# A graph network kernel on one core: the first layer norm and its two halves move from GpSimd to ACT and DVE

## The chip, the cores and the metric

The kernel runs on one core of a Trainium2 chip. The metric is the device time in microseconds; lower is better. The engines are named as in the profile: PE (TensorE, matmuls), DVE (VectorE), ACT (ScalarE), POOL (GpSimd) and SP (SyncE, which here only issues transfers).

## The reference

3125 nodes with 128 features, 103125 edges sorted by destination, four edge types. Cut to what matters:

```python
h = maximum(layernorm(x), 0)
x = x + L0(h)      # two SAGE layers: mean over the neighbours, two projections, norm; a batch norm between
h = maximum(layernorm(x), 0)
x = x + L1(h)      # three steps of a gated graph network with four edge types, then a gate
```

The first line is what the change is about: the layer norm of the input, cut at zero. The kernel feeds it to matmuls as two 16-bit numbers, a high half and a low half (the rest).

## The kernel before

**The build.** The kernel first turns the edge list into a dense count matrix, one tile of 128 target nodes after another (Q = 25 tiles, j = 0 to 24). For each tile, DVE writes one-hot operands (`tile_hots(j)`: eight instructions on L1024, five on L1030, seven on L1036). PE multiplies them in eight groups of eight small matmuls (`build(j)`, L390) into four pairs of PSUM banks. ACT copies each group's counts by type out of PSUM (`evict(j)`, L694) into one of two staging tiles `d_blk`. The counts over all types are a second copy of the same banks: ACT makes it for every fourth group (L692), DVE for the other six (`all_out`, L1003), one by one between its own instructions for tile j+1. Each of these copies by DVE first waits for ACT's copy of the same group. PE refills a pair of banks when both copies of it are made.

**SP's queue.** SP stores each finished tile to DRAM (`store(j)`, L265, 1.6 MB). Since there are two staging tiles, `evict(j)` waits until the store of tile j-2 has landed. Between the stores of tiles 7 and 8 SP does something else in the same queue: it writes the inverse degrees to DRAM (L271), waits for them, reads them back spread over all partitions (L275), and then issues `store(8)`.

**The first norm.** GpSimd waits for two semaphores of DVE (`slots_free`, which says that the memory of the edge slots, `rows`, is free, and `shift_made`), then computes `x * rstd + shift` in 25 instructions (L332), cuts at zero (L335), writes the high halves (L337) and the low halves (L339). Both halves lie in `d_xr`, which held x; `d_rows` holds the norm in 32 bits. PE's first pass over the finished matrix (L511 with the high halves, L512 with the low ones) waits for all three.

**After the build** come 14 passes of PE over the matrix for the two SAGE layers (L511, L512), the type biases (L526), and three steps of 25 tiles (L551 and the small matmuls after it), which take most of the time.

Of the kernel before, what the change touches and what calls it, by code (L numbers as in the profile page):

```python
# [13 lines left out]
Q = -(-N // P)  # L14
# [14 lines left out]
ALU = mybir.AluOpType  # L29
ACT = mybir.ActivationFunctionType  # L30
# [66 lines left out]
def dense_kernel(nc, x, src_r, dst_r, typ_r, weights, biases, b_et, consts, out, redo):  # L97


    with ExitStack() as ctx:  # L100
        def sb(name, shape, dt=F32):
# [7 lines left out]
        xr = sb("xr", [P, Q, D])  # L109
        rows = sb("rows", [P, Q, D])  # L110
        flat_x, flat_rows = (a[:, :, :].rearrange("p q f -> p (q f)") for a in (xr, rows))
        w = sb("w", [P, NW, P])
        bias = sb("bias", [P, NBIAS])
# [7 lines left out]
        rstd = sb("rstd", [P, Q])  # L121
# [89 lines left out]
            slots_mine slots_as_f kt_psum kt_copied slots_free inv_made inv_written inv_read atl_made bet_zero  # L211
            bet_in c4_psum c4_copied oh_ready ps_ready typed_out all_out tile_stored0 tile_stored1 dve_step pool_step
            ln_var ln_std shift_made rows_ready hi_ready lo_ready x_clear x_back sm_psum mean_ready sg_psum sg_sq
# [101 lines left out]
        def _(pool):  # L315
# [12 lines left out]

            pool.wait_ge(s["slots_free"], 1)
            pool.wait_ge(s["shift_made"], 1)  # L330
            for q in range(Q):
                ins = pool.tensor_scalar(rows[:, q, :], xr[:, q, :], rstd[:, q:q + 1], shift[:, q:q + 1], ALU.mult, ALU.add)  # L332
            ins.then_inc(s["pool_step"], 1)
            pool.wait_ge(s["pool_step"], 1)
            pool.tensor_single_scalar(flat_rows, flat_rows, 0.0, ALU.max).then_inc(s["rows_ready"], 1)  # L335
            pool.wait_ge(s["rows_ready"], 1)
            pool.tensor_copy(half_flat(hi0), flat_rows).then_inc(s["hi_ready"], 1)  # L337
            pool.wait_ge(s["hi_ready"], 1)
            pool.tensor_tensor(half_flat(lo0), flat_rows, half_flat(hi0), ALU.subtract).then_inc(s["lo_ready"], 1)  # L339
            pool.wait_ge(s["sm_psum"], NS)  # L340
# [4 lines left out]
        def _(pe):  # L345
# [145 lines left out]

            pe.wait_ge(s["rows_ready"], 1)
            pe.wait_ge(s["hi_ready"], 1)
# [166 lines left out]
        def _(act):  # L660
# [40 lines left out]
            evict(2)  # L701
            take_slots(2)
            for j in range(3, Q):
                evict(j)

            four = lambda g: (4 * (g % NS), 4 * (g % NS) + SIZES[g % NS] // P)
# [138 lines left out]
        def _(dve):  # L845
# [223 lines left out]
            for j in range(4, Q):  # L1069
                tile_hots(j)  # L1070
            for g in range((Q - 1) * TG8, GROUPS):
                if not act_takes(g):
                    all_out(Q - 1, g)
# [796 lines left out]
```

## Time and profile before

| what | us |
|---|---|
| median of three runs | 1574.39 (1573.98 to 1575.67) |
| the profiled execution, its own time | 1574.92 |
| its span, first to last instruction | 1573.1 |
| start to `tile_hots(4)` | 113.23 |
| the build from there to PE's first pass | 217.17 (113.23 to 330.40) |
| the passes of the two SAGE layers and the type biases | 218.94 (330.40 to 549.34) |
| the three steps, the gate and the output | 1023.76 |

The 1.8 us between the span and the execution's own time lie outside the span. PE is busy 86% of the whole span; but that is an average over stages: in the build it is DVE that is busy nearly all the time. The rows below are told by these stages: a row of the timeline gives start, duration, engine, line, operation, written and read names, how many instructions were merged, and in brackets for how long the engine idled before it and for what.

### The profile page before, as it was taken

How to read it: one execution, taken by the hardware profiler on the slowest of the kernel's cores; microseconds unless marked ns; L12 is line 12 of the kernel's file. 1: busy time of each engine (PE TensorE's matmuls, PEld its weight loads, DVE VectorE, ACT ScalarE, POOL GpSimd, SP SyncE). 2: the span in 40 equal slices, each digit the busy share in tenths (PEclk: the TensorE clock that was granted, in tenths of full speed). 3: DMA queues.
4: the chain of work that ended last, by engine and by line, in shares of the span. 5: the costliest groups of instructions: out<-in, count | busy, mean ns of one | idle time of the engine just before them, and what ended most of it. 6: DMA issues, size and time to landing. Idle time of an engine off the chain costs nothing.

```text
span 1573.1 us, 21351 instructions
## 1 busy us (share of the span) xinstructions
PE 1355.0 (86%) x8007; PEld 801.5 (51%) x8007; DVE 615.0 (39%) x1683; ACT 379.5 (24%) x761; POOL 70.9 (5%) x61
## 2 busy tenths in 40 slices
PE   1244656689999699999999899999998999999996
PEld 1233545554444365555555555555555555555553
DVE  5899979948676411111111211111112111111113
ACT  0344667732213411111111111111112111111111
POOL 3418000000000000000000000000000000000000
PEclk9855867789999699999999999999999999999997
DMA  6122554430100143333331333333332333333301
GB/s 211 55 84 89 178 236 191 187 126 1 41 1 0 47 192 124 125 125 126 122 125 58 125 125 125 125 125 125 125 125 88 135 126 125 122 124 127 122 31 42
DMA packets 25712, 176.46 MB, mean 112 GB/s; under 512 B 5883, under 2 KB 9250, under 8 KB 12738
## 3 DMA queue, kind: packets, MB, share of 16 engines
q1 hardware_dynamic: 24834, 175.01, 29.1%
q0 software_dynamic: 832, 0.85, 0.3%
q8 instruction: 27, 0.44, 0.1%
q14 instruction: 19, 0.16, 0.0%
HBM read 129.92 MB, written 45.93 MB: 112 GB/s over the span
## 4 chain that ended last, share of the span: by engine, by line
PE 75%; DVE 19%; DMA 2%; ACT 2%; SPq 1%; issue 1%; DVEq 0%; ACTq 0%
PE banks L551 51%; DVE d_work L1024 6%; DVE d_work L1030 4%; PE banks L566 4%; PE banks L511 4%; PE banks L512 4%; PE banks L574 2%; PE banks L575 2%; DVE d_wide L1003 2%; DVE d_work L1036 1%; PE banks L577 1%; PE banks L576 1%; DMA d_inv_dram<-d_inv_any 1%; DMA adj<-d_blk 1%; PE banks L450 1%
## 5 line engine op out<-in xcount | busy, mean ns | idle before, releaser
L551 PE MATMUL banks<-d_wide,d_rows 128*128 128x512 fp8e4 (+1 forms) x3750 | 819.4, 376 | 0.9 <-ACT d_wide L762 0.9
L551 PEld LDWEIGHTS banks<-d_wide,d_rows 128*128 128x128 f16 x3750 | 369.1, 99 | 395.5 <-issue 1.1
L390 PE MATMUL banks<-d_work 128*128 128x125 fp8e5 x1568 | 147.7, 273 | 132.7 <-DVE d_wide L1003 79.9
L1219 DVE SCALAR_TENSOR_TENSOR d_work<-banks,d_bias,d_work 128x128 f32<-128x128 f32 (+1 forms) x75 | 26.1, 348 | 497.8 <-ACT d_work L820 497.8
L390 PEld LDWEIGHTS banks<-d_work 128*128 128x128 fp8e5 x1568 | 130.2, 126 | 150.7 <-issue 67.1
L694 ACT ACTIVATE d_blk<-banks 128x800 uint16<-128x800 f32 x196 | 159.4, 840 | 114.6 <-PE banks L390 100.6
L819 ACT ACTIVATE d_work<-banks,d_brz 128x128 f32<-128x128 f32 (+1 forms) x75 | 27.4, 365 | 533.8 <-PE banks L577 533.8
L1024 DVE SCALAR_TENSOR_TENSOR d_work<-d_wide 128x256 int32<-128x256 bf16 x200 | 113.4, 706 | 0.2
L1211 DVE SCALAR_TENSOR_TENSOR d_blk<-banks,d_blk 128x128 f32 x72 | 21.0, 292 | 236.3 <-ACT d_blk L808 236.3
L566 PE MATMUL banks<-d_wide,d_w 128*128 128x128 f32 (+1 forms) x600 | 80.5, 278 | 0.0
L808 ACT ACTIVATE d_blk<-banks 128x128 f32 x72 | 20.0, 277 | 248.5 <-PE banks L559 248.5
L1030 DVE SCALAR_TENSOR_TENSOR d_work<-d_wide 128x320 int32<-128x320 bf16 x125 | 79.5, 746 | 0.0
L566 PEld LDWEIGHTS banks<-d_wide,d_w 128*128 128x128 f32 x600 | 74.2, 194 | 5.7
L574 PE MATMUL banks<-d_work,d_w 128*128 128x128 f32 (+1 forms) x300 | 59.7, 282 | 5.4 <-DVE d_work L1217 5.4
L574 PEld LDWEIGHTS banks<-d_work,d_w 128*128 128x128 f32 x300 | 52.4, 196 | 16.5 <-DVE d_work L1217 6.1
L1003 DVE TENSOR_SCALAR d_wide<-banks 128x200 uint16<-128x200 f32 x147 | 55.7, 379 | 13.1 <-ACT d_blk L694 13.1
L511 PE MATMUL banks<-d_wide,d_blk 128*128 128x512 fp8e4 (+1 forms) x175 | 60.3, 359 | 0.5 <-DVE d_blk L1133 0.5
L512 PE MATMUL banks<-d_wide,d_blk 128*128 128x512 fp8e4 (+1 forms) x175 | 60.2, 360 | 0.0
L511 PE MATMUL banks<-d_wide,d_xr 128*128 128x512 fp8e4 (+1 forms) x175 | 58.7, 352 | 1.2 <-ACT d_blk L694 1.2
L575 PE MATMUL banks<-d_blk,d_w 128*128 (+2 forms) x300 | 59.5, 281 | 0.0
L512 PE MATMUL banks<-d_wide,d_xr 128*128 128x512 fp8e4 (+1 forms) x175 | 58.6, 352 | 0.0
L575 PEld LDWEIGHTS banks<-d_blk,d_w 128*128 128x128 f32 x300 | 47.0, 198 | 0.0
(194 smaller groups left out, 1007.6 us busy)
## 6 DMA issues: line engine op xcount, KB each, us to landing
d_wide<-adj SPq DMA_DIRECT2D x73, 1600.0 KB, 6.8
adj<-d_blk SPq DMA_DIRECT2D x25, 1600.0 KB, 5.3
shifted<-d_blk SPq DMA_DIRECT2D x8, 408.0 KB, 4.3
d_blk<-d_inv_dram SPq DMA_DIRECT2D x2, 1600.0 KB, 9.6
out<-d_xr SPq DMA_DIRECT2D x6, 256.0 KB
d_w<-weights SPq DMA_DIRECT2D x1, 1088.0 KB
d_blk<-dst_r SPq DMA_DIRECT2D x2, 408.0 KB, 4.4
d_rows<-shifted,d_row_at POOLq DMA_INDIRECT x26, 2.5
```

Source lines behind the costliest of these rows:

```text
L390: ins = pe.matmul(B[:, 2 * (g % 4) + i // 4, (i % 4) * HQ:(i % 4 + 1) * HQ], oh_low[:, buf, n, :], oh_high[:, buf, n, 0:HQ], start=True, s ...
L511: pe.matmul(got, high[:, q, :], edges, start=q == 0, stop=False)
L512: ins = pe.matmul(got, low[:, q, :], edges, start=False, stop=q == Q - 1)
L551: ins = pe.matmul(B[:, bank, 0:K * few], part[:, q, :], a4[:, q, :, 0:few], start=q == 0 and part is hi, stop=q == last_q and part is lo)
L566: ins = pe.matmul(B[:, 7, 0:few], w[:, WET + k, :], sums[bank][:, k * few:(k + 1) * few], start=k == 0, stop=k == K - 1)
L574: pe.matmul(B[:, 3, m * P:m * P + few], w[:, WIH + m, :], aT[:, 0:few], start=True, stop=False)
L575: pe.matmul(B[:, 3, m * P:m * P + few], w[:, WHH + m, :], hT[:, at], start=False, stop=True)
L694: act.activation(stage16[:, j % 2, :, at].rearrange("p x (h i) -> p x h i", h=2), made[:, 0:K * Q], ACT.Copy, scale=64.0).then_inc(s["type ...
L819: act.activation(rT[:, 0:few], B[:, 3, 0:few], ACT.Sigmoid, bias=brz[:, 0:1]).then_inc(s["sig_done"], 1)
L1003: dve.tensor_scalar(au16[:, j, :, at].rearrange("p q (h i) -> p q h i", h=2), made[:, K * Q:HQ], 64.0, None, ALU.mult).then_inc(s["all_out ...
L1024: dve.scalar_tensor_tensor(out=low_r[:, b, i], in0=lows[:, j], scalar=float(i), in1=bits(w_low, j).unsqueeze(1).to_broadcast([P, LREP, PAI ...
L1030: dve.scalar_tensor_tensor(out=q_r[:, b, i], in0=qs[:, j], scalar=float(i), in1=bits(w_typ, j).unsqueeze(1).to_broadcast([P, QREP, PAIRS]) ...
```

## The change

The five kinds of GpSimd instruction of the first norm go. ACT computes `max(x * rstd + shift, 0)` in one instruction per 128 columns (an activation with `Relu`, per-partition scale and bias, the form that L730 has for the second norm): five of them after the evictions of each of the tiles 4 to 8, so 25 in all. After the evictions of tile 9 it writes the high halves in one instruction over 3200 columns. DVE writes the low halves, also in one instruction over 3200 columns, after the one-hots of tile 11. The semaphore counts follow; PE's wait for the norm goes from 1 to 5.

```diff
@@ gpsimd
-            pool.wait_ge(s["slots_free"], 1)
-            pool.wait_ge(s["shift_made"], 1)
-            for q in range(Q):
-                ins = pool.tensor_scalar(rows[:, q, :], xr[:, q, :], rstd[:, q:q + 1], shift[:, q:q + 1], ALU.mult, ALU.add)
-            ins.then_inc(s["pool_step"], 1)
-            pool.wait_ge(s["pool_step"], 1)
-            pool.tensor_single_scalar(flat_rows, flat_rows, 0.0, ALU.max).then_inc(s["rows_ready"], 1)
-            pool.wait_ge(s["rows_ready"], 1)
-            pool.tensor_copy(half_flat(hi0), flat_rows).then_inc(s["hi_ready"], 1)
-            pool.wait_ge(s["hi_ready"], 1)
-            pool.tensor_tensor(half_flat(lo0), flat_rows, half_flat(hi0), ALU.subtract).then_inc(s["lo_ready"], 1)
             pool.wait_ge(s["sm_psum"], NS)
             pool.memset(xr[:, N // P, :], 0.0).then_inc(s["x_clear"], 1)
@@ tensor
-            pe.wait_ge(s["rows_ready"], 1)
+            pe.wait_ge(s["rows_ready"], 5)
             pe.wait_ge(s["hi_ready"], 1)
             pe.wait_ge(s["lo_ready"], 1)
@@ scalar
+            def first_rows(a, b):
+
+                for q in range(a, b):
+                    ins = act.activation(rows[:, q, :], xr[:, q, :], ACT.Relu, bias=shift[:, q:q + 1], scale=rstd[:, q:q + 1])
+                ins.then_inc(s["rows_ready"], 1)
+
             for j in range(3, Q):
                 evict(j)
+                if j == 4:
+                    act.wait_ge(s["slots_free"], 1)
+                    act.wait_ge(s["shift_made"], 1)
+                if 4 <= j < 9:
+                    first_rows((j - 4) * 5, (j - 3) * 5)
+                if j == 9:
+                    act.wait_ge(s["rows_ready"], 5)
+                    act.activation(half_flat(hi0), flat_rows, ACT.Copy).then_inc(s["hi_ready"], 1)
@@ vector
             for j in range(4, Q):
                 tile_hots(j)
+                if j == 11:
+                    dve.wait_ge(s["hi_ready"], 1)
+                    dve.tensor_tensor(half_flat(lo0), flat_rows, half_flat(hi0), ALU.subtract).then_inc(s["lo_ready"], 1)
```

In the rows of an order, a line is the source line in the kernel it belongs to (the changed kernel's lines differ by a few from those of before), and the names in brackets are the semaphores waited on.

ACT's queue before, from the last evictions of tile 6 into tile 7 (`d_blk` is the staging tile, `d_wide` the count matrix):

```order
L692 ACTIVATE d_wide<-banks 128x25x8 [waits d_ps_ready]
L694 ACTIVATE d_blk<-banks 128x100x8
L694 ACTIVATE d_blk<-banks 128x100x8 [waits d_ps_ready,d_tile_stored1]
L694 ACTIVATE d_blk<-banks 128x100x8 [waits d_ps_ready] x2
L692 ACTIVATE d_wide<-banks 128x25x8 [waits d_ps_ready]
```

Now, from the same place, with L683 for L694 and L681 for L692:

```order
L681 ACTIVATE d_wide<-banks 128x25x8 [waits d_ps_ready]
L683 ACTIVATE d_blk<-banks 128x100x8
L696 ACTIVATE d_rows<-d_xr,d_shift,d_rstd 128x128 x5
L683 ACTIVATE d_blk<-banks 128x100x8 [waits d_ps_ready,d_tile_stored1]
L683 ACTIVATE d_blk<-banks 128x100x8 [waits d_ps_ready] x2
```

Five instructions of the norm stand between the last eviction of one tile and the first of the next; the same piece stands after each of the tiles 4 to 8. At the boundary between tiles 9 and 10 the queue now reads:

```order
L681 ACTIVATE d_wide<-banks 128x25x8 [waits d_ps_ready]
L683 ACTIVATE d_blk<-banks 128x100x8
L708 ACTIVATE d_xr<-d_rows 128x3200 [waits d_rows_ready]
L683 ACTIVATE d_blk<-banks 128x100x8 [waits d_ps_ready,d_tile_stored0]
L683 ACTIVATE d_blk<-banks 128x100x8 [waits d_ps_ready] x2
```

The high halves come just ahead of the instruction that waits for the store of tile 8. On DVE, at the end of `tile_hots(11)`, the changed kernel has:

```order
L1040 SCALAR_TENSOR_TENSOR d_work<-d_wide 128x64 x3
L1007 TENSOR_SCALAR d_wide<-banks 128x25x8 [waits d_typed_out]
L1077 TENSOR_TENSOR d_xr<-d_rows,d_xr 128x3200 [waits d_hi_ready]
L1028 SCALAR_TENSOR_TENSOR d_work<-d_wide 128x4x64 [waits d_ps_ready]
L1028 SCALAR_TENSOR_TENSOR d_work<-d_wide 128x4x64 x5
```

The low halves stand between the last copy of tile 10's groups and the first one-hots of tile 12; before, nothing stood there. GpSimd's queue after its loads of the edge slots, before:

```order
L327 TENSOR_TENSOR d_blk<-d_blk 128x816 [waits d_edges_in,d_order_in]
L332 TENSOR_SCALAR d_rows<-d_xr,d_rstd,d_shift 128x128 [waits d_shift_made,d_slots_free]
L332 TENSOR_SCALAR d_rows<-d_xr,d_rstd,d_shift 128x128 x24
L335 TENSOR_SCALAR d_rows<-d_rows 128x3200 [waits d_pool_step]
L337 CAST d_xr<-d_rows 128x3200 [waits d_rows_ready]
L339 TENSOR_TENSOR d_xr<-d_rows,d_xr 128x3200 [waits d_hi_ready]
```

Of these only L327 is left in the changed kernel; the small memset on L341 follows it directly.

## Rows read from the trace of the kernel before

**Rows 1.** The chain that ended last, 100 to 345 us: shares of lines.

```profile
by line: DVE d_work L1024 34.1%; DVE d_work L1030 21.7%; DVE d_wide L1003 9.4%; DVE d_work L1036 7.6%; DMA d_inv_dram<-d_inv_any 5.9%; DMA adj<-d_blk 4.9%; PE banks L511 3.0%; PE banks L512 2.8%; ACT d_blk L694 2.3%; SPq L275 1.4%; DVE d_de
```

**Rows 2.** Busy time by stretches: tiles 4 and 5; 6; 7 to 10; 11; 12 to 23.

```profile
core 0: us, PE busy (x) PEld busy (x) DVE busy (x) ACT busy (x) POOL busy (x), PEclk, DMA share, GB/s
113.23:131.57 18.34, 10.37 (x98) 9.02 (x99) 18.34 (x52) 10.46 (x15) 18.34 (x21) 0.59 0.23 96
131.57:156.55 24.98, 7.19 (x66) 6.23 (x66) 24.98 (x27) 7.10 (x10) 19.00 (x4) 0.57 0.15 63
156.55:191.81 35.26, 22.77 (x258) 20.29 (x259) 35.26 (x106) 27.27 (x40) 0.00 (x0) 0.77 0.46 153
191.81:211.41 19.60, 5.76 (x66) 4.89 (x65) 8.97 (x27) 6.62 (x10) 0.00 (x0) 0.62 0.77 313
211.41:317.15 105.74, 67.54 (x769) 59.56 (x768) 105.74 (x314) 81.30 (x120) 0.00 (x0) 0.76 0.45 187
```

**Rows 3.** Timeline of GpSimd, the first norm.

```profile
111.38 21.26 POOL L332 TENSOR_SCALAR d_rows<-d_xr,d_rstd,d_shift 128x128 f32<-128x128 f32 x25 [50.17 <-DVEq L1061]
132.73 8.40 POOL L335 TENSOR_SCALAR d_rows<-d_rows 128x3200 f32<-128x3200 f32 x1
141.19 3.18 POOL L337 CAST d_xr<-d_rows 128x3200 f16<-128x3200 f32 x1
144.46 6.34 POOL L339 TENSOR_TENSOR d_xr<-d_rows,d_xr 128x3200 f16<-128x3200 f32 x1
```

**Rows 4.** DVE's L1024: ns min/median/max, in tiles 4 and 5, then three single long ones.

```profile
L1024 DVE SCALAR_TENSOR_TENSOR d_work<-d_wide x16: 578/602/761, 113.2 to 125.9; 128x256 int32<-128x256 bf16 x16
...
L1024 DVE SCALAR_TENSOR_TENSOR d_work<-d_wide x3: 608/659/8409, 132.0 to 132.9; 128x256 int32<-128x256 bf16 x3
...
L1024 DVE SCALAR_TENSOR_TENSOR d_work<-d_wide x1: 3196/3196/3196, 141.6 to 141.6; 128x256 int32<-128x256 bf16 x1
...
L1024 DVE SCALAR_TENSOR_TENSOR d_work<-d_wide x1: 6320/6320/6320, 144.9 to 144.9; 128x256 int32<-128x256 bf16 x1
```

**Rows 5.** Timeline: ACT and DVE at tile 7, and the waits around tile 10.

```profile
166.00 2.40 ACT L694 ACTIVATE d_blk<-banks 128x800 uint16<-128x800 f32 x3 [1.27 <-PE banks L390]
168.01 0.37 DVE L1003 TENSOR_SCALAR d_wide<-banks 128x200 uint16<-128x200 f32 x1
...
171.64 0.84 ACT L694 ACTIVATE d_blk<-banks 128x800 uint16<-128x800 f32 x1 [0.50 <-PE banks L390]
...
173.84 3.36 SPq L271 DMA_DIRECT2D d_inv_dram<-d_inv_any  x2
...
188.76 3.49 SPq L275 DMA_DIRECT2D d_blk<-d_inv_dram  x2
...
204.33 2.29 ACT L694 ACTIVATE d_blk<-banks 128x800 uint16<-128x800 f32 x3 [13.27 <-DMA adj<-d_blk]
205.20 0.37 DVE L1003 TENSOR_SCALAR d_wide<-banks 128x200 uint16<-128x200 f32 x1 [10.63 <-ACT d_blk L694]
```

**Rows 6.** Costs of ACT's form for the norm and of its copies.

```profile
L730 ACT ACTIVATE d_work<-d_xr,d_shift,d_rstd x25: 477/479/493, 457.6 to 537.5; 128x128 f32<-128x128 f32 x25
...
500.07 1.65 ACT L730 ACTIVATE d_work<-d_xr,d_shift,d_rstd 128x128 f32<-128x128 f32 x4 [0.45 <-DVE d_shift L949]
...
L734 ACT ACTIVATE d_rows<-d_work x7: 309/629/630, 459.3 to 538.0; 128x512 f16<-128x512 f32 x6, 128x128 f16<-128x128 f32 x1
```

**Rows 7.** Costs of DVE on two inputs from SBUF, and on one (busy us, mean ns).

```profile
L1117 DVE TENSOR_TENSOR d_blk<-d_work x7: 292/691/693, 450.7 to 535.0; 128x512 f32<-128x512 f32 x6, 128x128 f32<-128x128 f32 x1
...
L1179 DVE TENSOR_SCALAR d_blk<-d_blk,d_cols 128x3200 f32<-128x3200 f32 x1 | 1.9, 1947 | 0.0
```

**Rows 8.** PE at the start of two stages; clock before the last two numbers.

```profile
330.00:332.00 2.00, 1.60 (x8) 1.00 0.53 207
...
549.34:555.50 6.16, 6.16 (x38) 5.25 (x39) 0.29 (x1) 0.91 (x2) 0.00 (x0) 0.54 0.90 330
555.50:562.00 6.50, 6.50 (x41) 3.67 (x39) 0.00 (x0) 1.63 (x2) 0.00 (x0) 1.00 0.99 385
```

More of the change, by code:

```diff
@@ L211, in dense_kernel @@
             slots_mine slots_as_f kt_psum kt_copied slots_free inv_made inv_written inv_read atl_made bet_zero
-            bet_in c4_psum c4_copied oh_ready ps_ready typed_out all_out tile_stored0 tile_stored1 dve_step pool_step
+            bet_in c4_psum c4_copied oh_ready ps_ready typed_out all_out tile_stored0 tile_stored1 dve_step
             ln_var ln_std shift_made rows_ready hi_ready lo_ready x_clear x_back sm_psum mean_ready sg_psum sg_sq
```

## The prediction

> **What bounds the kernel now.** I read the chain that ended last first, cut to the stretch in which the first norm is computed [rows 1]. The three lines of DVE's one-hots and its copies out of PSUM hold 34.1 + 21.7 + 7.6 + 9.4 = 72.8% of it, two transfers most of the rest, and GpSimd is not named. So GpSimd's own finishing time is of no account: it ends at 144.46 + 6.34 = 150.8 us [rows 3], and PE's first use of its results comes at 330.40, some 180 us later. Next I read the busy times tile by tile [rows 2]. In twelve tiles without GpSimd (12 to 23) DVE is busy 105.74 of 105.74 us, 8.81 us a tile; the four tiles 7 to 10 give 35.26 / 4, again 8.81. ACT is busy 81.30 us there, so it idles (105.74 - 81.30) / 12 = 2.04 us a tile. DVE is the bound of the build, and whatever is added to it or taken from it moves the end of the build by as much.
>
> Two places are out of that step. Tile 6 takes 24.98 us, and tile 11 takes 19.60 us, of which DVE is busy only 8.97 [rows 2]. The second place is a wait: DVE idles 10.63 us for ACT, and ACT 13.27 us for the store of tile 8 [rows 5]. The first is not a wait: DVE counts as busy throughout, and three of its instructions, which elsewhere take some 0.6 us, took 8.409, 3.196 and 6.320 us [rows 4]. GpSimd's three long instructions took 8.40, 3.18 and 6.34 us, starting at 132.73, 141.19 and 144.46; DVE's started at 132.9, 141.6 and 144.9 [rows 3, 4]. Each DVE instruction is as long as the GpSimd instruction beside it. I read this as DVE held until GpSimd's instruction is over.
>
> **What goes.** Tile 6 falls from 24.98 to 8.81: 16.17 us. Tiles 4 and 5, beside GpSimd's 25 short instructions, took 18.34, which is 2 x 8.81 + 0.72: 0.72 us more. Together 16.89 us, all on DVE and so all on the path. The bounds for this term are 16.1 (the three long instructions alone, 17.93 less three normal ones of 0.6) and 16.9.
>
> What those short instructions cost is worth a closer look, because a rule says more. In tiles 4 and 5, DVE's L1024 took 602 ns in the median and 761 at most [rows 4] while GpSimd worked through 21.26 us of short instructions [rows 3]; nearly nothing was held. The Trainium skill's page "SBUF — State Buffer" (section "Who interferes with whom") says that a DVE instruction with two SBUF inputs and a GpSimd instruction that reads SBUF exclude one another for the whole of an instruction, and the later one blocks fully. For the three long instructions the trace agrees (8.409 beside 8.40 us). For the 25 short ones, 0.86 us each, it does not: by the rule each of DVE's 40 two-input instructions of these tiles would have waited for half of one on average, 40 x 0.43 = 17 us that now came free, where the rows leave 0.72 us. The sum goes by the rows.
>
> **What is added on ACT, the norm.** Five instructions per tile after the tiles 4 to 8, of the form of L730: 479 ns each, and a group of four takes 1.65 us, so each further one adds (1.65 - 0.48) / 3 = 0.39 us [rows 6]. Five take 0.48 + 4 x 0.39 = 2.05 us. Where do they fall? Between the tiles ACT idles 1.27 us [rows 5]. So the first eviction of the next tile starts 2.05 - 1.27 = 0.8 us late. DVE has slack there: at tile 7 ACT's first copy ended at 166.00 + 0.84 = 166.84 and DVE came for it only at 168.01, 1.17 us later [rows 5]. Inside the tile ACT waits once more, 0.50 us before the seventh group [rows 5], and catches up by that. So ACT ends tile 5 some 0.3 us late, starts tile 6 at 1.1 (still inside the slack), ends it at 0.6, starts tile 7 at 1.4 (0.2 beyond the slack, DVE gives way by that) and ends it at 0.9. This end matters, because it is there that SP's queue goes on: store of tile 7, then the inverse degrees out and back (issued at 173.84 and 188.76), then the store of tile 8, for which ACT waits until 204.33 [rows 5]. That sequence has a fixed length, so what ACT is late at the end of tile 7 is late at tile 10: 0.9 us. The bounds are 0 (all of it in the idle time, 2.04 against 2.05 us a tile) and 3 x 2.05 = 6.2 us (nothing hidden).
>
> **What is added inside the wait.** The norm's last two groups (2 x 2.05) and the high halves lie between the end of tile 7 and the start of tile 10's evictions. The high halves: L734 takes 309 ns for 128 columns and 629 for 512, that is 0.833 ns a column; for 3200 columns 0.309 + 3072 x 0.000833 = 2.87 us [rows 6]. Together 7.0 us, against 13.27 us in which ACT has nothing to do [rows 5]. Cost nothing; the cover is the wait for the store, and if it were gone this would cost up to 7.0 us. Queued behind the high halves is the first eviction of tile 10, for which DVE and PE wait; it is held by the store anyway. ACT's new waits on `slots_free` and `shift_made` come after tile 4's evictions, while GpSimd passed the same two at 111.38 [rows 3]; they cost nothing. A Relu needs no other table than the one loaded: L730 is the same function beside the same copies and root, and the order of the changed kernel has no new table load.
>
> Here too a rule speaks against the change. The rows say that DVE has no idle time in the build and ACT 2.04 us a tile. The Trainium skill's page "ScalarE: Activation LUTs" ("Rules for kernel authors") wants Relu and the like on VectorE, which it calls up to three times as fast. By the rule 25 or more instructions would go to the engine that is the bound, and each would count in full; on ACT they cost 0.9 us by the sum above. I follow the rows.
>
> **What is added on DVE.** The low halves, one instruction with two SBUF inputs over 3200 columns. L1117 takes 292 ns for 128 columns and 691 for 512, 1.04 ns a column [rows 7]. So 0.292 + 3072 x 0.00104 = 3.49 us. It stands after `tile_hots(11)`, behind the wait for the store (before, that point was at 211.41), where DVE is the bound again [rows 2], and behind it are the one-hots of tile 12 and with them all that follows. It is paid in full: 3.5 us. Its wait for the high halves is long satisfied. The bounds are 3.5, and 1.9 as for L1179, which works on as many columns but has one input [rows 7]; the operation is that of L1117, so I take its price.
>
> GpSimd's later memset and SP's queue are otherwise as before, and so is all work after the build; it starts earlier by what the build gains.
>
> **Sum.** 16.9 - 0.9 - 3.5 = 12.5 us. Against the profiled execution: 1574.92 - 12.5 = 1562.4. That execution lies 0.5 above the median of the runs, so the forecast against the median is 1574.39 - 12.5 = **1561.9 us**, 0.8% faster.
>
> **Rival 1: ACT's norm is not hidden ahead of the store of tile 7.** ACT's idle time of 2.04 us a tile is no more than the 2.05 us added, and if PE's groups come late because ACT is late, the idle pieces don't close. With nothing hidden, 6.2 us instead of 0.9: 1567.2 us. For it: the tight balance. Against it: two of the idle pieces are waits for PE, which ACT meets later without loss.
>
> **Rival 2: the clock.** PE's granted clock changes between 1.2 and 2.4 GHz through the build. At 330 it was full as the first pass began; at 549.34 PE started at half and worked without a gap for 6.16 us before it had the full clock [rows 8]. The change moves both starts. If the first pass now starts as the stage at 549.34 did, it loses half of 6.16 us, 3.1: 1565.0. If the stage at 549.34 now starts at full clock, it gains 3.1: 1558.8.
>
> **Rival 3: all of ACT's added time ends up on the path.** 5 x 2.05 + 2.87 + 3.5 = 16.6 us against 16.9: 1574.1, no change. It would need the wait for the store to vanish, which nothing in the change does.
>
> **Rival 4, the other side: DVE's long instructions are not GpSimd's doing.** If tile 6 has its 24.98 us from something of its own, nothing goes, and the additions stay: 1574.39 + 0.9 + 3.5 = 1578.8 us. It decides as soon as less than 4.4 of the 16.9 us go away. Against it: three durations and three starts that match, and no such tile among the others. The same time would come if the work were still beside DVE on GpSimd, but its queue in the changed kernel holds none of it.
>
> **How the numbers follow.** Chances: the forecast 0.72, rival 1 (or a good part of it) 0.12, rival 2 0.11, rival 3 0.02, rival 4 0.03. The range takes in the forecast with the bounds of its terms, rival 2 on both sides, and reaches to rival 1: 1558.5 to 1567.2. A measurement of this kernel tells 0.2% (3 us) from no change. Faster by more than that: 0.95; within: 0.02; slower: 0.03.
>
> **What would show it.** Right: tile 6 takes about 8.8 us on DVE and no L1028 (the old L1024) is longer than 0.8 us; ACT waits 13.3 - 7.0 + 0 = some 6 us for the store of tile 8, with DVE's wait for ACT still near 10 us; the instruction on L1077 takes 3.5 us and the tile that it follows is longer by that; PE's first pass starts near 318 us; everything after it takes as long as before. Wrong: long one-hot instructions without GpSimd (rival 4), the store of tile 7 issued more than 2 us behind DVE's step (rival 1), a first pass that starts at 318 but with an end of the span that doesn't move by 12 (rival 2), or a wait of ACT for the store that is gone (rival 3).

## The result and the profile after

| what | before | after |
|---|---|---|
| median of four runs on the same chip, us | 1574.66 (1573.98 to 1575.67) | 1560.72 (1560.17 to 1562.37) |
| after / before | | 0.9913, 95% interval 0.9896 to 0.9930 |
| the profiled execution, its own time / its span | 1574.92 / 1573.1 | 1562.37 / 1560.6 |

The changed kernel is 0.9% faster, and the forecast of 1561.9 us lies 1.2 us above its median. The profiled execution is the slowest of the four, so it is read against 1574.92 - 12.5 = 1562.4, as in the prediction.

The busy times by stretches of the changed kernel, the stretches of [rows 2] (tiles 4 and 5; 6; 7 to 10; 11), then the low halves, then tiles 12 to 23:

```profile
core 0: us, PE busy (x) PEld busy (x) DVE busy (x) ACT busy (x) POOL busy (x), PEclk, DMA share, GB/s
114.86:132.45 17.59, 10.40 (x97) 9.06 (x98) 17.59 (x52) 11.09 (x17) 0.00 (x0) 0.58 0.23 95
132.45:141.31 8.86, 5.67 (x66) 4.97 (x67) 8.86 (x27) 8.39 (x17) 0.00 (x0) 0.81 0.45 187
141.31:176.51 35.20, 22.13 (x257) 19.43 (x258) 35.20 (x105) 33.41 (x60) 0.00 (x0) 0.76 0.50 164
176.51:194.66 18.15, 6.77 (x66) 5.81 (x67) 9.11 (x27) 8.69 (x11) 0.00 (x0) 0.52 0.76 317
194.66:198.06 3.40, 3.34 (x32) 3.17 (x31) 3.40 (x2) 2.39 (x4) 0.00 (x0) 0.54 0.86 361
198.06:303.80 105.74, 65.88 (x737) 57.85 (x738) 105.74 (x313) 79.00 (x118) 0.00 (x0) 0.76 0.42 176
```

The second number of a row is what counts. Tile 6 fell from 24.98 to 8.86; tiles 7 to 10 and 12 to 23 took what they took before, with GpSimd at zero in all of them. With the stages around them, the 12.5 us between the spans come apart like this:

| stretch | before | after | difference |
|---|---|---|---|
| start to `tile_hots(4)` | 113.23 | 114.86 | +1.63 |
| tiles 4 and 5 | 18.34 | 17.59 | -0.75 |
| tile 6 | 24.98 | 8.86 | -16.12 |
| tiles 7 to 10 | 35.26 | 35.20 | -0.06 |
| tile 11 | 19.60 | 18.15 | -1.45 |
| low halves | | 3.40 | +3.40 |
| tiles 12 to 23 | 105.74 | 105.74 | 0 |
| tile 24 to PE's first pass | 13.25 | 12.78 | -0.47 |
| first pass to the three steps | 218.94 | 220.09 | +1.15 |
| the steps to the end of the span | 1023.76 | 1023.93 | +0.17 |
| sum | | | -12.50 |

What the lines of the one-hots and of the norm took, from the views of those two lines (ns min/median/max, first and last start in us):

```profile
L1028 DVE SCALAR_TENSOR_TENSOR d_work<-d_wide x62: 574/613/682, 114.9 to 178.7; 128x256 int32<-128x256 bf16 x62
...
L696 ACT ACTIVATE d_rows<-d_xr,d_shift,d_rstd x25: 482/490/504, 131.7 to 168.9; 128x128 f32<-128x128 f32 x25
```

The three instructions of 8409, 3196 and 6320 ns in [rows 4] have no successor: the longest of 62 is 682 ns. The timeline around the norm and the round trip of the inverse degrees, after (start, duration, engine, line, and in brackets the idle time and its cause), to be held against [rows 5]:

```profile
131.69 2.02 ACT L696 ACTIVATE d_rows<-d_xr,d_shift,d_rstd 128x128 f32<-128x128 f32 x5
...
158.60 3.35 SPq L271 DMA_DIRECT2D d_inv_dram<-d_inv_any  x2
...
172.26 0.81 SPq L275 DMA_DIRECT2D d_blk<-d_inv_dram  x2
...
175.70 2.88 ACT L708 ACTIVATE d_xr<-d_rows 128x3200 f16<-128x3200 f32 x1
...
187.58 2.29 ACT L683 ACTIVATE d_blk<-banks 128x800 uint16<-128x800 f32 x3 [8.99 <-DMA adj<-d_blk]
188.44 0.37 DVE L1007 TENSOR_SCALAR d_wide<-banks 128x200 uint16<-128x200 f32 x1 [9.04 <-ACT d_blk L683]
...
194.66 3.47 DVE L1077 TENSOR_TENSOR d_xr<-d_rows,d_xr 128x3200 f16<-128x3200 f32 x1
```

Five instructions of the norm took 2.02 us (2.05 expected), the high halves 2.88 (2.87), the low halves 3.47 (3.49). The inverse degrees were sent 158.60 - 141.31 = 17.29 us after the start of tile 7; before, 173.84 - 156.55 = 17.29 as well. So ACT was not late at all at the end of tile 7. The wait for the store of tile 8 is still there, 9 us long on ACT and on DVE.

The stretches at PE's first pass after, two us each:

```profile
318.00:320.00 2.00, 2.00 (x7) 0.64 (x5) 0.00 (x0) 0.00 (x0) 0.00 (x0) 0.50 0.99 410
320.00:322.00 2.00, 2.00 (x9) 0.86 (x8) 0.00 (x0) 0.00 (x0) 0.00 (x0) 0.84 0.53 224
322.00:324.00 2.00, 2.00 (x11) 0.90 (x10) 0.00 (x0) 0.00 (x0) 0.00 (x0) 1.00 0.00 0
```

The number after the five engines is PE's granted clock. Before, it was full (2.4 GHz) as the pass began [rows 8]; now the pass began at half (1.2 GHz) and had the full one only from about 321 on. That stage became 1.15 us longer.

### The profile page after: what moved, and what is told of

Same layout as the page of the kernel before. It is cut to its first block, busy times and chain, and to the rows that moved or that the text cites. A ratio compares the mean times of both kernels' runs of the same rounds, so it can differ in the third digit from the quotient of the medians.

```text
span 1560.6 us, 21350 instructions
## 1 busy us (share of the span) xinstructions
PE 1352.5 (87%) x8007; PEld 798.6 (51%) x8007; DVE 601.7 (39%) x1684; ACT 388.7 (25%) x787; POOL 31.3 (2%) x33
## 4 chain that ended last, share of the span: by engine, by line
PE 75%; DVE 18%; ACT 2%; DMA 2%; issue 1%; SPq 1%; DVEq 0%; ACTq 0%
PE banks L540 51%; DVE d_work L1028 6%; PE banks L555 4%; DVE d_work L1034 4%; PE banks L500 4%; PE banks L501 4%; PE banks L563 2%; PE banks L564 2%; DVE d_wide L1007 2%; DVE d_work L1040 1%; PE banks L566 1%; PE banks L565 1%; DMA adj<-d_blk 1%; ACT d_blk L683 1%; PE banks L515 1%
## 5 line engine op out<-in xcount | busy, mean ns | idle before, releaser
L683 ACT ACTIVATE d_blk<-banks 128x800 uint16<-128x800 f32 x196 | 158.1, 842 | 90.7 <-PE banks L379 81.2
L1028 DVE SCALAR_TENSOR_TENSOR d_work<-d_wide 128x256 int32<-128x256 bf16 x200 | 98.7, 629 | 0.2
```

Source lines behind the costliest of these rows:

```text
L683: act.activation(stage16[:, j % 2, :, at].rearrange("p x (h i) -> p x h i", h=2), made[:, 0:K * Q], ACT.Copy, scale=64.0).then_inc(s["type ...
L1028: dve.scalar_tensor_tensor(out=low_r[:, b, i], in0=lows[:, j], scalar=float(i), in1=bits(w_low, j).unsqueeze(1).to_broadcast([P, LREP, PAI ...
```

## The experiments

Twelve kernels ran, each beside the kernel before, whose medians were 1575.3 to 1575.8 us. The theory: each of GpSimd's three long instructions holds DVE for its own length, short ones hardly do; what is added to ACT lies in idle time; what is added to DVE counts in full where DVE is the bound and nothing in the wait of tile 11. The main rivals: that GpSimd's sheer amount of work holds DVE, or that tile 6 is slow by itself; that the wait is what hides ACT's added work; and that the changed kernel's gain has another source. The two versions the diffs start from are the kernel before and the changed one.

### Is it GpSimd, and is it the length of an instruction?

**The three long instructions moved to tile 11.** Kernel before; GpSimd waits for tile 9's evictions first:

```diff
+            pool.wait_ge(s["typed_out"], 10 * TG8)
             pool.tensor_single_scalar(flat_rows, flat_rows, 0.0, ALU.max).then_inc(s["rows_ready"], 1)
```

> The kernel before with one wait more: GpSimd starts its three long instructions (8.4, 3.2 and 6.3 us) only when all of tile 9 is evicted, which is where DVE starts tile 11 and soon waits 10.6 us for ACT. Theory (a long GpSimd instruction holds DVE, at whatever tile): tile 6 falls to 8.8 us, the long one-hot instructions turn up in tile 11, and about 12 of the 18 us fall into DVE's wait and its few instructions before it; DVE comes out of it 4 to 6 us late: 1575.0 - 16.2 + 5 = 1564 us, tile 11 being 24 to 26 us long. Rival (tile 6 is slow for a reason of its own): tile 6 keeps its 25 us and the time is 1575.

Measured: 1564.90 us (1563.41 to 1565.79), ratio 0.9935 (0.9919 to 0.9952). Timeline and stretches (tile 6, tile 11) of this kernel:

```profile
175.04 9.14 POOL L336 TENSOR_SCALAR d_rows<-d_rows 128x3200 f32<-128x3200 f32 x1 [41.61 <-ACT d_blk L695]
175.09 19.22 DVE L1025 SCALAR_TENSOR_TENSOR d_work<-d_wide 128x256 int32<-128x256 bf16 x6
184.25 3.19 POOL L338 CAST d_xr<-d_rows 128x3200 f16<-128x3200 f32 x1
187.52 6.35 POOL L340 TENSOR_TENSOR d_xr<-d_rows,d_xr 128x3200 f16<-128x3200 f32 x1
...
130.99:139.88 8.89, 5.44 (x66) 4.84 (x67) 8.89 (x28) 6.67 (x10) 2.45 (x2) 0.85 0.45 186
175.09:200.35 25.26, 7.01 (x66) 6.24 (x67) 25.26 (x28) 6.72 (x10) 18.62 (x3) 0.60 0.62 252
```

The stretch goes where GpSimd's instructions go. Tile 6 is as short as any other, and the six one-hots of tile 11 take 19.22 us instead of some 2.8. The two tiles together took 34.15 us instead of 24.98 + 19.60 = 44.58, which is the gain: for the most part DVE is held while it would have waited. It comes out of the last held instruction at 175.09 + 19.22 = 194.3, some 5.6 us after the eviction that it would have waited for (ACT is released at 187.88 and needs some 0.8 us for the first group). The rival that tile 6 is slow by itself (rival 4 of the prediction) has fallen.

**The cut at zero in 25 pieces.** Kernel before, same work on GpSimd:

```diff
-            pool.tensor_single_scalar(flat_rows, flat_rows, 0.0, ALU.max).then_inc(s["rows_ready"], 1)
+            for q in range(Q):
+                ins = pool.tensor_single_scalar(rows[:, q, :], rows[:, q, :], 0.0, ALU.max)
+            ins.then_inc(s["rows_ready"], 1)
```

> The kernel before with GpSimd's cut at zero (3200 columns in one instruction, 8.4 us) made as 25 instructions of 128 columns. The high and low halves stay in one instruction each. Theory A (a GpSimd instruction holds DVE for its whole length, long or short): 25 short ones hold DVE for about as long, 8 us or more in pieces; 1574.7 or somewhat more. Theory B (short instructions hold it little, as the 25 of the norm did with 0.72 us in all): DVE runs through them, no one-hot instruction is longer than 1 us there, and 7 to 8 us come free: about 1567.

Measured: 1569.07 us (1567.87 to 1569.70), ratio 0.9962 (0.9948 to 0.9977). Timeline:

```profile
135.24 15.18 POOL L336 TENSOR_SCALAR d_rows<-d_rows 128x128 f32<-128x128 f32 x25
...
149.57 11.42 DVE L1026 SCALAR_TENSOR_TENSOR d_work<-d_wide 128x256 int32<-128x256 bf16 x6
...
150.49 3.19 POOL L339 CAST d_xr<-d_rows 128x3200 f16<-128x3200 f32 x1
153.76 6.34 POOL L341 TENSOR_TENSOR d_xr<-d_rows,d_xr 128x3200 f16<-128x3200 f32 x1
```

The cut now keeps GpSimd busy for 15.18 us instead of 8.40, yet the kernel is 6.2 us faster, a little less than theory B's 7 to 8: it is not the amount of GpSimd's work that holds DVE, but the length of one instruction. The two that stayed long hold DVE as before (11.42 us for six one-hots).

**All three in pieces.** Kernel before, with the high and the low halves in 25 pieces too; nothing moves to another engine:

```diff
+            for q in range(Q):
+                ins = pool.tensor_single_scalar(rows[:, q, :], rows[:, q, :], 0.0, ALU.max)
...
+            for q in range(Q):
+                ins = pool.tensor_copy(hi0[:, q, :], rows[:, q, :])
...
+            for q in range(Q):
+                ins = pool.tensor_tensor(lo0[:, q, :], rows[:, q, :], hi0[:, q, :], ALU.subtract)
```

> The kernel before with all three long GpSimd instructions (cut, high halves, low halves) made as 25 instructions of 128 columns each; everything stays on GpSimd, nothing is added to ACT or DVE. Theory (what costs DVE is the length of one GpSimd instruction; the pieces of the cut cost under 1 us in all): no one-hot instruction over 1 us, tiles at 9.0 to 9.2 us while GpSimd works, 1575.0 - 16.2 + 1.5 = 1560 us, that is what the changed kernel has, without moving anything. Rival (pieces of an instruction with two inputs, or with 16-bit output, hold DVE more): 1563 to 1570 us.

Measured: 1560.21 us (1559.37 to 1563.03), ratio 0.9910 (0.9893 to 0.9926), as fast as the changed kernel. Timeline and tiles 6 to 10:

```profile
160.80 14.73 POOL L344 TENSOR_TENSOR d_xr<-d_rows,d_xr 128x128 f16<-128x128 f32 x25
...
131.65:140.82 9.17, 6.36 (x66) 5.40 (x67) 9.17 (x27) 6.83 (x10) 9.08 (x12) 0.56 0.44 180
140.82:150.16 9.34, 6.51 (x66) 5.71 (x67) 9.34 (x27) 6.88 (x10) 9.34 (x17) 0.68 0.45 190
150.16:160.02 9.86, 5.65 (x66) 5.08 (x67) 9.86 (x27) 6.77 (x10) 9.79 (x26) 0.84 0.49 194
160.02:171.64 11.62, 6.47 (x66) 5.68 (x66) 11.62 (x28) 7.10 (x10) 11.53 (x21) 0.65 0.43 110
171.64:181.35 9.71, 7.35 (x65) 6.39 (x65) 9.71 (x28) 7.09 (x10) 3.88 (x7) 0.50 0.74 244
...
189.41 0.37 DVE L1009 TENSOR_SCALAR d_wide<-banks 128x200 uint16<-128x200 f32 x1 [5.27 <-ACT d_blk L700]
```

Pieces are not free. The five tiles take 49.70 us, 5.65 more than 5 x 8.81; the tile that lies wholly beside the subtraction, with two inputs per piece, took 11.62. Most of that fell into the wait of tile 11, which is 5.27 us here instead of 10.63. So the length of an instruction is not all: 25 pieces with two inputs cost DVE more than 25 with one.

### Where DVE can take the low halves

**One tile earlier.** Changed kernel, `if j == 11` becomes `if j == 10`, which puts the low halves ahead of the one-hots and the wait of tile 11:

```diff
-                if j == 11:
+                if j == 10:
                     dve.wait_ge(s["hi_ready"], 1)
```

> The changed kernel with one line moved: DVE writes the low halves after tile_hots(10) in place of tile_hots(11), so ahead of its wait for the store of tile 8 (9.0 us in the changed kernel). Theory (DVE's own work is the bound except in that wait): the 3.4 us of the instruction come out of the wait, which falls to about 4 to 6 us, and tile 12 starts 3.4 us earlier; 1557.3 us. DVE would first wait some 2 us for the high halves, inside the same cover. Rival (the wait is set by when DVE arrives, for instance because the store is issued later): the wait stays near 9 us and the time at 1560.7.

Measured: 1557.37 us (1556.50 to 1558.68), ratio 0.9890 (0.9874 to 0.9907). Timeline:

```profile
177.90 3.49 DVE L1077 TENSOR_TENSOR d_xr<-d_rows,d_xr 128x3200 f16<-128x3200 f32 x1 [2.48 <-ACT d_xr L708]
...
187.63 0.37 DVE L1007 TENSOR_SCALAR d_wide<-banks 128x200 uint16<-128x200 f32 x1 [3.56 <-ACT d_blk L683]
```

The instruction and its wait for the high halves take 5.97 us, and the wait for the store shrinks from 9.04 to 3.56. The 3.4 us that the changed kernel pays come free.

**The low halves back on GpSimd.** Changed kernel, with the subtraction after ACT's high halves:

```diff
+            pool.wait_ge(s["hi_ready"], 1)
+            pool.tensor_tensor(half_flat(lo0), flat_rows, half_flat(hi0), ALU.subtract).then_inc(s["lo_ready"], 1)
```

> The changed kernel with the low halves back on GpSimd, right after ACT's high halves; the norm and the high halves stay on ACT. They then run from about 178.6 us on, which is in DVE's wait for ACT (179.4 to 188.4 in the changed kernel), 6.3 us long. Theory (a long GpSimd instruction costs DVE only the time in which DVE has work): no long DVE instruction, or one that ends with GpSimd's inside the wait, and DVE is rid of its own 3.5 us: 1557.3 us. Rival (a GpSimd instruction of 3200 columns costs the kernel its own length wherever it stands): 1560.7 - 3.5 + 6.3 = 1563.5 us.

Measured: 1558.06 us (1557.54 to 1560.87), ratio 0.9897 (0.9881 to 0.9914). Timeline:

```profile
175.21 2.85 DVE L1030 SCALAR_TENSOR_TENSOR d_work<-d_wide 128x256 int32<-128x256 bf16 x6
177.35 6.69 POOL L330 TENSOR_TENSOR d_xr<-d_rows,d_xr 128x3200 f16<-128x3200 f32 x1 [115.63 <-ACT d_xr L710]
...
187.25 0.37 DVE L1009 TENSOR_SCALAR d_wide<-banks 128x200 uint16<-128x200 f32 x1 [9.19 <-ACT d_blk L685]
```

GpSimd's long instruction now starts at 177.35, just before DVE runs into its wait at 178.06; the six one-hots keep their 2.85 us. The two overlap by 0.7 us without DVE being held; it is GpSimd's instruction that is longer here, 6.69 us instead of 6.34. A long instruction of GpSimd costs nothing where DVE has nothing to do.

### Is ACT's slack really used up, and what hides its work?

**The norm twice.** Changed kernel; each group of five is computed twice, with the same result:

```diff
+                    ins = act.activation(rows[:, q, :], xr[:, q, :], ACT.Relu, bias=shift[:, q:q + 1], scale=rstd[:, q:q + 1])
+                ins.then_inc(s["first_time"], 1)
+                act.wait_ge(s["first_time"], b // 5)
+                for q in range(a, b):
```

> The changed kernel in which ACT computes each group of five of the norm twice (the second after the first is written), so 2 us and a short wait more after each of the tiles 4 to 8; results are the same. Theory (the first five fit into ACT's idle time of 2.04 us a tile, and no more fits): three of the five additions stand ahead of the store of tile 7 and come out in full, 3 x 2.2 = 6.6 us, the two behind it are covered by the wait for the store, of which 9.0 us are left: 1567.3 us. Rival (ACT has more slack, since a later ACT only moves its waits for PE): under 2 us more, 1562.5 or less.

Measured: 1567.19 us (1565.19 to 1568.37), ratio 0.9952 (0.9936 to 0.9969). The stretches of tiles 6 and 7, and DVE's wait in tile 7:

```profile
129.96:140.15 10.19, 7.40 (x66) 6.44 (x67) 9.04 (x27) 9.91 (x20) 0.00 (x0) 0.50 0.39 162
140.15:150.84 10.69, 7.32 (x66) 6.42 (x66) 8.99 (x28) 10.41 (x22) 0.00 (x0) 0.57 0.37 153
...
144.64 0.37 DVE L1011 TENSOR_SCALAR d_wide<-banks 128x200 uint16<-128x200 f32 x1 [1.70 <-ACT d_blk L683]
```

The first 2.05 us a tile cost nothing, the second cost most of theirs: 10.19 - 8.81 = 1.4 and 10.69 - 8.81 = 1.9 us, with ACT busy for 10.41 of the 10.69 us and DVE waiting for it. The changed kernel stands at the edge of ACT's idle time, as 2.04 against 2.05 had said.

**The round trip early, in the kernel before.** The inverse degrees are written after the store of tile 3, not 7; reading them back stays where it is:

```diff
-            for j in range(8):
+            for j in range(4):
                 store(j)
...
+            for j in range(4, 8):
+                store(j)
             sp.wait_ge(s["inv_written"], 32)
```

> The kernel before with the write of the inverse degrees issued after the store of tile 3 in place of that of tile 7; the read back stays between the stores of tiles 7 and 8. SP's wait for the write is then long over. Theory (the wait around tile 10 is this round trip in SP's queue, 14.9 us of it the write): the store of tile 8 is issued at the end of its evictions, DVE's wait of 10.6 us goes or falls under 2, and the time is 1575.0 - 10 = 1565 us; tile 6 keeps its 25 us. Rival (the store itself, or the read, sets the wait): some 5 us of it stay, 1570 us.

Measured: 1564.70 us (1564.20 to 1565.30), ratio 0.9932 (0.9915 to 0.9948). Timeline:

```profile
122.62 3.31 SPq L271 DMA_DIRECT2D d_inv_dram<-d_inv_any  x2
...
194.91 0.37 DVE L1005 TENSOR_SCALAR d_wide<-banks 128x200 uint16<-128x200 f32 x1 [0.42 <-ACT d_blk L696]
```

Of the wait of 10.63 us in tile 11, 0.42 is left, and the kernel is 10.8 us faster.

**The same edit in the changed kernel.** Here it also takes away the cover under which the prediction had put the high halves and two groups of the norm.

> The changed kernel with the write of the inverse degrees issued after the store of tile 3, as e7 did to the kernel before. The wait for the store of tile 8, under which ACT's high halves and two groups of its norm lay, goes. Theory (these were hidden only by that wait; the norm's groups mostly fit ACT's idle time between tiles in any case): DVE's wait of 9.0 us goes but for some 2 us, in which DVE waits for ACT, late by its 2.88 us of high halves less about 1 us of slack: 1560.7 - 9.0 + 2 = 1553.7 us. Rival (all of it was hidden by that wait alone): 2 x 2.02 + 2.88 = 6.9 us come back: 1558.6 us.

Measured: 1552.00 us (1551.18 to 1554.62), ratio 0.9858 (0.9841 to 0.9874), so 8.7 less than the changed kernel, and 9.1 less than its repetition below, which ran beside this one. Timeline:

```profile
175.33 2.88 ACT L710 ACTIVATE d_xr<-d_rows 128x3200 f16<-128x3200 f32 x1
176.13 2.81 DVE L1030 SCALAR_TENSOR_TENSOR d_work<-d_wide 128x256 int32<-128x256 bf16 x6
178.09 2.31 ACT L685 ACTIVATE d_blk<-banks 128x800 uint16<-128x800 f32 x3
178.97 0.37 DVE L1009 TENSOR_SCALAR d_wide<-banks 128x200 uint16<-128x200 f32 x1
...
185.17 3.47 DVE L1079 TENSOR_TENSOR d_xr<-d_rows,d_xr 128x3200 f16<-128x3200 f32 x1
```

The first evictions of tile 10 follow the high halves at once, at 178.09, and the first is finished some 2.31 / 3 = 0.8 us later, at 178.9. DVE ends its six one-hots at 176.13 + 2.81 = 178.94 and finds it ready. Tile 11 takes 185.17 - 176.13 = 9.04 us. The cover is gone and the price in tile 11 is 9.04 - 8.81 = 0.2 us, where the prediction had said up to 7.0. The time, too, is better than the expectation of 1553.7. Only tile 7 became longer (9.75 us, with 0.77 of waiting for ACT, which waits 1.02 for the store of tile 5, now behind the write of the inverse degrees).

### Putting the pieces together

**GpSimd's first difference early.** The kernel of the low halves one tile earlier, with the difference of L327 ahead of the loads of the edge slots:

```diff
+            pool.wait_ge(s["order_in"], 48)
+            pool.wait_ge(s["edges_in"], 16)
+            pool.tensor_tensor(order, dstr, dstn, ALU.subtract).then_inc(s["order_made"], 1)
             pool.wait_ge(s["shifted_out"], 16 * COPIES)
```

> The kernel of e1_low_in_wait (the changed kernel with the low halves after tile_hots(10)) in which GpSimd's one remaining long instruction, the difference on L327 (816 columns with two inputs, 1.92 us), comes ahead of its 26 loads of edge slots, at about 23.4 us, when DVE waits for the input. Theory (it held DVE for its length at 59.3 us, where one one-hot instruction took some 2 us too long): the first 113 us are 1.5 to 2 us shorter: 1555.5 us. Rival (the loads of slots start later by 2 us and DVE waits for them, or nothing was held): no gain, 1557.4 us or a little more.

Measured: 1555.69 us (1555.14 to 1557.56), ratio 0.9879 (0.9863 to 0.9895). First a line of the kernel before, where this difference lies beside one-hots:

```profile
59.06 3.27 DVE L1030 SCALAR_TENSOR_TENSOR d_work<-d_wide 128x320 int32<-128x320 bf16 x2
```

Then the same two one-hots in this kernel:

```profile
58.82 1.23 DVE L1034 SCALAR_TENSOR_TENSOR d_work<-d_wide 128x320 int32<-128x320 bf16 x2
```

GpSimd's difference ran there from 59.30 on, for 1.92 us. It is a fourth place of the same kind: 3.27 - 1.23 = 2.04 us. The medians differ by 1.7 us, which by itself is within what two medians can differ by (the intervals of their ratios overlap). The start of `tile_hots(4)` says more: 110.44 in this kernel, 110.02 and 111.01 in the two below that have the same edit, and 112.38 to 114.86 in the eleven executions without it.

**Both, with ACT and with pieces.** The kernel just shown with the round trip early, and beside it the kernel before with all in pieces, the early difference and the round trip early, in which GpSimd keeps the norm.

> The kernel of e8_order_early (ACT and DVE do the norm and the halves, low halves after tile_hots(10)) with the write of the inverse degrees early. Theory: its wait of 4.5 us for the store goes, of which ACT's lateness by the high halves takes 1 to 2 back; DVE's wait of 2 us for the high halves stays: 1555.7 - 4.5 + 1.5 = 1552.7 us, below every kernel so far. Rival (ACT is too late without that wait): 1555.

> The kernel of e9_all_in_pieces (everything on GpSimd, in pieces) with the write of the inverse degrees early and the difference of L327 ahead of the slot loads. Theory: e9 had 5.3 us of the wait left, which go, and the early difference brings 1.7 us as in e8: 1560.2 - 5.3 - 1.7 = 1553.2 us; the stretching of DVE's tiles 8 to 10 by the two-input pieces (some 4 us in e9) is now on the path and stays in that number. Rival (the wait also covered part of what the pieces cost): 1555 to 1557.

Measured: 1551.65 us (1551.35 to 1553.97), ratio 0.9855 (0.9839 to 0.9872), and 1551.45 us (1550.90 to 1553.17), ratio 0.9848 (0.9832 to 0.9865). With the 1552.00 above, three versions stand together at 1.5% below the kernel before and 0.6% below the changed one. The early difference brought nothing clear on top in the first. Its timeline says where that went:

```profile
140.92 0.37 DVE L1009 TENSOR_SCALAR d_wide<-banks 128x200 uint16<-128x200 f32 x1 [1.68 <-ACT d_blk L685]
...
176.19 3.49 DVE L1079 TENSOR_TENSOR d_xr<-d_rows,d_xr 128x3200 f16<-128x3200 f32 x1 [2.49 <-ACT d_xr L710]
```

Without the wait of tile 11, the place after tile 10 is too early for the low halves: DVE waits 2.49 us for the high ones. The low halves after tile 11, together with the other two edits, were not run.

In the second, the tiles 6 to 10, in which GpSimd makes its pieces:

```profile
129.24:179.13 49.89, 33.03 (x322) 28.80 (x322) 49.89 (x132) 34.02 (x50) 41.41 (x77) 0.61 0.68 231
```

Nothing covers the pieces any more: the five tiles take 49.89 - 44.05 = 5.8 us too long, all of it on the path, and tile 11 has no wait (8.83 us). The first pays in other places: 1.9 us in tile 7 (10.69 us long), the 2.49 us of waiting, and 3.49 us for the low halves. Both reach the end of tile 11 at about the same time, the first at 188.4 and the second at 188.0 us.

**The changed kernel again.** The wait in tile 11 had come out shorter after the change (on ACT 8.99 us, where the prediction had 13.27 less 7.0). This run asks whether that is the change or the execution.

> The changed kernel once more, beside the three others, to see how much its time moves between executions in places that the change does not touch (the first 113 us, and the round trip of the inverse degrees). Theory: the tiles 4 to 10 and the tiles from 12 on repeat to 0.1 us; the median is 1560 to 1561.5. Rival (the gain of 14 us against a forecast of 12.5 is a systematic term that the sum lacked): DVE's wait for ACT in tile 11 is again shorter than the 10.6 us of before by 1.5 us or more, and the median is at or below 1560.5.

Measured: 1561.06 us (1560.15 to 1562.11), ratio 0.9908 (0.9892 to 0.9925). Timeline of this execution:

```profile
156.15 3.34 SPq L271 DMA_DIRECT2D d_inv_dram<-d_inv_any  x2
...
171.65 1.53 SPq L275 DMA_DIRECT2D d_blk<-d_inv_dram  x2
...
187.56 2.30 ACT L683 ACTIVATE d_blk<-banks 128x800 uint16<-128x800 f32 x3 [11.41 <-DMA adj<-d_blk]
```

The median lies in the range expected, the tiles 4 and 5, and 6, repeat to 0.03 us, and the tiles 7 to 10 to 0.12 (35.32 us). The same code waited 11.41 us here and 8.99 in the execution above. From the write of the inverse degrees to ACT's release it took 187.56 - 156.15 = 31.41 us, and 187.58 - 158.60 = 28.98 in the other. The kernel before had 204.33 - 173.84 = 30.49, between the two. Of the ten executions in which the write stands behind the store of tile 7, the six with the norm on ACT took 28.98 to 31.41 us for this, the four with it on GpSimd 29.58 to 30.49. So the 1.45 us that tile 11 gained is scatter of the transfers and not the change. The first stretch scatters as much: this execution reached `tile_hots(4)` at 112.45, the one above at 114.86, with the same code, so the 1.63 us lost there are not the change's doing either.

## Why the prediction held

**What goes.** Forecast 16.89 us, measured 0.75 + 16.12 = 16.87. The mechanism is shown: the stretch moves with GpSimd's long instructions to tile 11 and goes away when they are cut. One reading on the way was wrong, without effect: beside DVE's 72.8% of the chain, two transfers hold 5.9 + 4.9 = 10.8% [rows 1], which is not most of the remaining 27.2%.

A line that the prediction did not look at narrows the mechanism. It is from the timeline of DVE before:

```profile
144.68 0.35 DVE L1003 TENSOR_SCALAR d_wide<-banks 128x200 uint16<-128x200 f32 x1
```

GpSimd's subtraction ran from 144.46 on [rows 3]. By these spans DVE's copy, whose one input lies in PSUM, went through beside it in its usual 0.35 us, and the next one-hot, with two inputs from SBUF, was held for 6.320 us. This is one copy in one place. All long DVE instructions shown here are one-hots with two inputs; no run sets another kind beside a long GpSimd instruction.

**Short instructions.** The prediction had weighed the lock for a whole instruction against the trace and had gone by the rows. The pieces confirm it: 25 of some 0.6 us each (15.18 / 25) cost tiles 6 and 7 together less than one us (131.08 to 149.57, against 2 x 8.81), while the single instruction of 8.40 held one of DVE's for 8.41. For pieces with two inputs the price was larger (11.62 instead of 8.81 in one tile).

**ACT's norm before the store of tile 7.** Forecast 0.9 us, bounds 0 to 6.2; measured 0.0. This term was mis-sized. The step that failed is the count of idle pieces: it took ACT's 1.27 us between the tiles and 0.50 inside one as all there was, so that lateness grew from tile to tile. Taken over a tile, ACT had 2.04 us against 2.02 to add, and it was caught up each time. Rival 1 fell, and the kernel with the norm twice shows how near it had been: the next 2 us a tile are paid for the most part. Rival 3 fell too: the wait for the store stayed. Of the page that the prediction set against ACT (the Trainium skill, "ScalarE: Activation LUTs", "Rules for kernel authors") it left out a condition: the page gives the factor of up to about three for bf16, and the norm here is in 32 bits. No run here puts the norm on DVE.

**High halves inside the wait.** Forecast nothing; measured nothing. But the cover was named wrongly, in part. Not only the wait hides them: with the wait gone tile 11 is only 0.2 us longer, since ACT's idle time and the slack ahead of DVE's copy take them up. The prediction's "up to 7.0 us" if the wait were gone was far too high a bound.

**Low halves on DVE.** Forecast 3.5, measured 3.40, in full on the path. One tile earlier they are free, by 3.4 us.

**The length of the round trip.** The prediction called it fixed. It is not: 28.98, 30.49 and 31.41 us in three executions. ACT's wait was forecast at some 6 us and was 8.99 and 11.41; DVE's was forecast near 10 and was 9.04 and 11.43. ACT's forecast was low because it subtracted all 7.0 us from the wait: two groups of the norm lay in idle time between tiles. Only the high halves, 2.88 us, were taken from the wait, which gives 13.27 - 2.88 = 10.4; with a round trip 1.51 us shorter in one execution and 0.92 longer in the other that is 8.9 and 11.3, where 8.99 and 11.41 were measured.

**The clock.** Rival 2 (1565.0) came true by a part: the first pass started at half clock, and its stage took 1.15 us more instead of 3.1. The half clock itself cost more: from the start of the pass to the small matmuls (L402, before L413) that follow its first part it took 329.81 - 316.58 = 13.23 us, before 341.63 - 330.40 = 11.23. Of these 2.0 us some 0.85 came back within the stage. Late in it, from 184 to 196 us behind its start, the granted clock was 0.97 against 0.77 before, which fits, but nothing shows that it is the cause. In the repeated execution the half clock fell into the first pass too, from 317.8 to 320.8, and the stage took 536.8 - 316.5 = 220.3 us. Why the clock was low there at the new start and not at the old was not tried.

**The sum.** With the terms as measured, 16.87 - 0 - 3.40 = 13.5 us. The two things that the sum didn't have, 1.15 us in the stage of the first pass and 1.63 - 1.45 - 0.06 - 0.47 + 0.17 = -0.18 elsewhere, bring it to 12.5. So the forecast of 12.5 was met by two terms that were right to 0.1 us and by two misses of about one us with opposite signs, ACT's term and the clock's. That the profiled execution hits 1562.4 so exactly is luck: besides these two misses, the 1.63 us lost in the first stretch and the 1.45 gained in tile 11, both scatter, cancel as well. By the medians the gain was 1574.66 - 1560.72 = 13.9.

## What to carry to other kernels

When a line's instructions are elsewhere 0.6 us long and now and then several us, look at what GpSimd does at that moment: one long instruction there can stop DVE for its whole length. Cutting it into pieces of 128 columns brought as much here as moving it to other engines (1560.21 against 1560.72 us), and moving it to where DVE waits brought most of that (1564.90). Give moved work to the engine that idles in each step, and only as much as it idles; and put what must go to the bound engine into its wait, not behind it. Look for transfers in SP's queue for which the queue itself waits: starting one of them four tiles earlier was worth three quarters of the whole change (10.8 against 13.9 us).

## What had not been expected of the hardware

- A GpSimd subtraction over 3200 columns takes 6.34 us whole and 14.73 in 25 pieces, the cut at zero 8.40 and 15.18, the high halves 3.18 and 9.63. Pieces cost GpSimd 1.8 to 3.0 times as much, here beside a busy DVE, and DVE far less. Whether the pieces are slower by themselves or are held up by DVE is not shown.
- Writing the inverse degrees to DRAM, two transfers of 13 KB behind the store of tile 7, took 188.76 - 173.84 = 14.9 us until SP could go on, 13.7 after, and 15.5 in the repetition. That is about half of the 30.49, 28.98 and 31.41 us until ACT's release, and it varies by more than the other half (15.6, 15.3 and 15.9).
